# Two of five probability chunks turned by VectorE and DRAM instead of TensorE, and attended one step later

## What was changed

Chunks 2 and 3 of the five (the late chunks) are no longer turned by TensorE. VectorE turns their 32x32 blocks into a new tile, one DMA stores that tile to DRAM (512 KB), and four DMAs read it back with the blocks in their turned places. ScalarE and GpSimd split the result into high and low part at the start of the next step, and TensorE multiplies it with the values in the next step, between the halves of the query projection. Only the last step keeps all five chunks on TensorE. The transposes of the next queries move ahead of the attention products. ScalarE and VectorE take several of their tasks in another order, and wq and wo of the next group are loaded in four parts each over several steps rather than whole.

```diff
+LATE = 2
+LATE_CHUNKS = range(KC - 1 - LATE, KC - 1)
+EARLY_CHUNKS = [*range(KC - 1 - LATE), KC - 1]
...
+        prob_turned = at("prob_turned", 93184, [P, D // PAGE, LATE, QH, PAGE], F32)
...
+        prob_rows = nc.dram_tensor("prob_rows", (P, D // PAGE, LATE * QH * PAGE), F32, kind="Internal").ap()
...
+        def late(t):
+
+            return t[:, KC - 1 - LATE:KC - 1, :].rearrange("p c n -> p (c n)")
...
+            def load_wq(g, w, which):
+                for c in which:
+                    if c == 2 and g > 0:
+                        sp.wait_ge(s_wqd, g * 64 + 32)
+                    sp.dma_start(wq_in[w][:, c], ap["wq"][g, :, c]).then_inc(s_wqd, 16)
+
+            def load_wo(g, w, which):
+                for h in which:
+                    if g > 0 and h > 0:
+                        sp.wait_ge(s_wod, g * 64 + h * 16)
+                    sp.dma_start(wo_in[w][:, h], ap["wo"][g, :, h]).then_inc(s_wod, 16)
+
+            def bounce_late(n):
+
+                sp.wait_ge(s_lt, n)
+                sp.dma_start(prob_rows.rearrange("q j n -> q (j n)"),
+                             prob_turned[:].rearrange("p j c h b -> p (j c h b)")).then_inc(s_ls, 16)
+                sp.wait_ge(s_ls, 16 * n)
+                sp.wait_ge(s_pv, n)
+                for j in range(D // PAGE):
+                    sp.dma_start(f32(late(pTl))[cut(j, PAGE)].rearrange("a (i n) -> a i n", i=D // PAGE),
+                                 prob_rows[:, j].rearrange("(i a) n -> a i n", a=PAGE)).then_inc(s_ld, 16)
...
-                    load_wq(g + 1, 1 - w)
...
+                for b in range(2, B):
+                    n = g * B + b
+                    if not last and b < 4:
+                        load_wq(g + 1, 1 - w, (2 * b - 4, 2 * b - 3))
+                    load_kv(g, b, b % 2, n)
+                    load_mask(b, b % 2, n)
+                    if g == 0:
+                        store_xs(b, xs_of[b % 2])
                     else:
-                        load_xs(b, u, n)
-
-                for u in (0, 1):
-                    load_step(2 + u, u)
+                        load_xs(b, b % 2, n)
+                    bounce_late(n - 1)
+                    if not last and b >= 4:
+                        if b == 4:
+                            sp.wait_ge(s_wo, g * B + 1)
+                        load_wo(g + 1, 1 - w, (b - 4,))
                 if not last:
-                    sp.wait_ge(s_wo, g * B + 1)
...
                         load_xs(u, u, n)
+                        bounce_late(n - 1)
+                else:
+                    bounce_late(G * B - 1)
...
+            def late_lo(n):
+                gp.wait_ge(s_lh, n)
+                gp.tensor_tensor(late(pTl), f32(late(pTl)), f32(late(pTh)), ALU.subtract).then_inc(s_ll, 1)
...
+                if not is_step(n, 1):
+                    late_lo(number(gp, n - 1))
...
+            def late_hi(n):
+
+                act.wait_ge(s_ld, n * (16 * (D // PAGE)))
+                copy(late(pTh), f32(late(pTl))).then_inc(s_lh, 1)
...
-                copy(v[u][0][:, KC - 1, :], ps[:, 5, D:2 * D])
-                values(n, u)
+                copy(v[u][0][:, KC - 1, :], ps[:, 5, D:2 * D]).then_inc(s_vnh, 1)
+
+            def square_queries(n):
                 act.wait_ge(s_q, n + 1)
                 act.activation(junk[:, 0:QH, :].rearrange("p h d -> p (h d)"), ps[:, 4, :], ACT.Square).then_inc(s_sq, 1)
 
...
-                attended(n)
+                if not is_step(n, 1):
+                    late_hi(number(act, n - 1))
                 for h in range(QH):
                     act.wait_ge(s_s[h], n)
                     act.activation(prob[:, h, :], prob[:, h, :], ACT.Exp, bias=neg_max[:, h:h + 1], scale=-1.0,
                                    accum_out=row_sum[:, h:h + 1]).then_inc(s_e, 1)
                 if last:
+                    attended(n)
                     x2_hi(0)
                     x2_hi(1)
                     w3_hi(0)
                 else:
+                    project(n, 1 - u)
                     keys(n)
-                    project(n, 1 - u)
-                for c in range(KC):
-                    if c == KC - 1 and wq_split_late(g, b):
+                    attended(n)
+                    values(n, 1 - u)
+                    if wq_split_late(g, b):
                         act.wait_ge(s_xsl, B)
-                        split_wq(g + 1, 1 - w, (0, 1))
-                    act.wait_ge(s_ptt, n * KC - (KC - 1 - c))
-                    copy(pTh[:, c, :], ps[:, c % 4, :]).then_inc(s_pth[c], 1)
+                        split_wq(g + 1, 1 - w, (0,))
+                    square_queries(n)
+                for k, c in enumerate(early_chunks(last)):
+                    act.wait_ge(s_ptt, turns_of(n, k))
+                    copy(pTh[:, c, :], ps[:, k % 4, :]).then_inc(s_pth, 1)
+                if wq_split_late(g, b):
+                    split_wq(g + 1, 1 - w, (1,))
...
-                dve.wait_ge(s_vh, n + 1)
+                dve.wait_ge(s_vnh, n + 1)
...
+            def turn_late(n):
+
+                dve.wait_ge(s_pn, n * QH)
+                for k, c in enumerate(LATE_CHUNKS):
+                    ins = dve.transpose(prob_turned[:, :, k].rearrange("p j h b -> p h j b"),
+                                        prob[:, :, cut(c)].rearrange("p h (j b) -> p h j b", b=PAGE))
+                ins.then_inc(s_lt, 1)
...
-                attended(n)
                 inverse(2)
                 inverse(3)
                 if last:
+                    attended(n)
                     x2_lo(0)
                     x2_lo(1)
                 else:
                     rope_k(n, shifted(b, 1), 1 - u)
+                    turn_late(n)
+                    attended(n)
                     rope_q(n, shifted(b, 1))
-                for c in range(KC):
-                    if c == KC - 1 and wq_split_late(g, b):
-                        split_wq(g + 1, 1 - w, (0,))
-                    dve.wait_ge(s_pth[c], n)
-                    lo(pTl[:, c, :], ps[:, c % 4, :], pTh[:, c, :]).then_inc(s_ptl, 1)
+                for k, c in enumerate(early_chunks(last)):
+                    dve.wait_ge(s_pth, turns_of(n, k))
+                    lo(pTl[:, c, :], ps[:, k % 4, :], pTh[:, c, :]).then_inc(s_ptl, 1)
+                if wq_split_late(g, b):
+                    split_wq(g + 1, 1 - w, (0,))
...
+            def late_cols(c):
+
+                return [late(t).rearrange("p (i c h b) -> p c h i b", c=LATE, h=QH, b=PAGE)[:, c - LATE_CHUNKS[0]]
+                        for t in (pTh, pTl)]
...
-                    project_q(next_w, next_xs)
-
-
-                def turn(c):
+                    project_q(next_w, (0, 1), next_xs)
+
+                if not is_step(n, 1):
+                    pe.wait_ge(s_ll, n - 1)
+                    for c in LATE_CHUNKS:
+                        ins = mm3(ps[:, 6, :], both(v[1 - u], c), late_cols(c), False, c == LATE_CHUNKS[-1])
+                    ins.then_inc(s_pv, 1)
+                if not last:
+                    project_q(next_w, (2, 3), next_xs)
+
+                chunks = early_chunks(last)
+
+                def turn(k):
                     for h in range(QH):
-                        if c == 0:
+                        if k == 0:
                             pe.wait_ge(s_pn, n * QH - (QH - 1 - h))
-                        ins = pe.transpose(ps[:, c % 4, cut(h)], prob[:, h, cut(c)], ident[:])
+                        ins = pe.transpose(ps[:, k % 4, cut(h)], prob[:, h, cut(chunks[k])], ident[:])
                     ins.then_inc(s_ptt, 1)
 
-                def attend(c):
-                    pe.wait_ge(s_ptl, n * KC - (KC - 1 - c))
-                    return mm3(ps[:, 6, :], both(v[u], c), both((pTh, pTl), c), c == 0, c == KC - 1)
-
-                for c in range(KC - 1):
-                    turn(c)
+                def attend(k):
+                    pe.wait_ge(s_ptl, turns_of(n, k))
+                    return mm3(ps[:, 6, :], both(v[u], chunks[k]), both((pTh, pTl), chunks[k]), k == 0, k == KC - 1)
+
+                for k in range(min(len(chunks), 4)):
+                    turn(k)
 
                 pe.wait_ge(s_otl, n)
                 pe.wait_ge(s_acc, n)
                 pe.wait_ge(s_wol, g * QH + QH)
                 project_out(1 - w if is_row(b, 0) and not is_step(g, 0) else w)
+                if not last:
+                    turn_queries(n)
                 pe.wait_ge(s_vl, n)
                 pe.wait_ge(s_vnl, n)
                 attend(0)
-                turn(KC - 1)
+                if last:
+                    turn(KC - 1)
                 attend(1)
                 if not last:
-                    turn_queries(n)
-                for c in range(2, KC):
-                    ins = attend(c)
-                ins.then_inc(s_pv, 1)
+                    turn_key(n)
+                for k in range(2, len(chunks)):
+                    ins = attend(k)
+                if last:
```

(61 more changed lines are left out.)

## The program it belongs to

```python
x = x + L0(x)          # gated MLP with per-batch adapters
x = x + L1(x)          # linear plus gated low-rank experts
x = x + L2(x)          # attention, below
x = x + L3(x)          # per-batch weight matrix
...
q = rope(rmsnorm(x @ Wq.T)); k = rope(rmsnorm(x @ Wk.T)); v = x @ Wv.T   # 32 query heads, 8 key heads, D = 128
k_all = concat([k_cache[block_table], k]); v_all = concat([v_cache[block_table], v])   # 512 + 128 keys
scores = einsum('bqhd,bkhd->bhqk', q, k_all) * SCALE
probs = softmax(where(valid, scores, -1e30))
o = einsum('bhqk,bkhd->bqhd', probs, v_all)
return o.reshape(b, s, 4096) @ Wo.T
```

## The kernel as it stood

| | |
|---|---|
| median of three runs | 1395.25 us (1394.26 to 1395.59) |
| the profiled execution, own time | 1393.62 us |
| its span | 1392.0 us |
| busy: TensorE (PE), VectorE (DVE), ScalarE (ACT), GpSimd (POOL) | 98%, 72%, 56%, 52% |
| chain that ended last | PE 90%, DVE 5% |
| DMA queues' packet time, dynamic by hardware | 33.1% of 16 engines' span |
| granted TensorE clock | 0.998 |
| one attention step, from its first score matmul to that of the next step | 1005.82 to 1022.59, 16.77 us |
| in that step: GpSimd ends the fourth normalisation | 1013.85 |
| in that step: GpSimd's rotated key is ready | 1020.26 |
| ACT high half of one 128x512 chunk, mean | 603 ns |
| DVE low half of one 128x512 chunk, mean | 679 ns |
| SyncE, spacing of two DMA issues behind each other | about 0.53 us (1011.42, 1011.95, 1012.48) |

### One profiled run, no edit

The page is one execution under the profiler, slowest core; times in us unless marked ns, Lnnn a source line. Parts: engine busy times, 40 slices in busy tenths (PEclk is TensorE's granted clock), DMA queues, the critical chain, the costliest instruction groups (busy, mean ns, idle before and its releaser), DMA issues.

```text
span 1392.0 us, 24621 instructions
## 1 busy us (share of the span) xinstructions
PE 1369.8 (98%) x7744; PEld 1188.9 (85%) x7744; DVE 1005.6 (72%) x2232; ACT 779.5 (56%) x1624; POOL 721.5 (52%) x906
## 2 busy tenths in 40 slices
PE   8999999999999999999999999999999999999998
PEld 6888877788888888888888888888888888888886
DVE  4544422877787877887778877877887778777776
ACT  4644311465665666566666655665666666655564
POOL 0333145376565555556655665565556555655533
PEclk9999999999999999999999999999999999999999
DMA  8666576143244223333443343224322433332324
GB/s 189 215 223 226 198 264 201 35 116 101 70 138 109 71 70 116 101 70 73 121 113 77 77 119 101 70 71 116 101 70 71 118 107 81 78 75 75 98 79 182
DMA packets 213942, 159.54 MB, mean 115 GB/s; under 512 B 143446, under 2 KB 188119, under 8 KB 208599
## 3 DMA queue, kind: packets, MB, share of 16 engines
q1 hardware_dynamic: 209752, 124.82, 33.1%
q0 software_dynamic: 4096, 33.56, 7.0%
HBM read 152.04 MB, written 39.86 MB: 138 GB/s over the span
## 4 chain that ended last, share of the span: by engine, by line
PE 90%; DVE 5%; issue 1%; ACT 1%; POOL 1%; DMA 1%; SPq 0%; DVEq 0%; POOLq 0%; ACTq 0%
PE ps L1221 25%; PE ps L1223 25%; PE ps L1222 25%; PE ps L1479 10%; PE ps L1401 2%; PE ps L1238 1%; DVE w_lo L885 1%; PE ps L1405 1%; DVE wq_lo L885 0%; ACT b_up L647 0%; POOL prob L628 0%; PE ps L1315 0%; PE ps L1314 0%; DVE prob L1149 0%; DMA xT<-in_xT 0%
## 5 line engine op out<-in xcount | busy, mean ns | idle before, releaser
L628 POOL TENSOR_SCALAR prob<-prob,row_inv 128x640 f32<-128x640 f32 x256 | 202.0, 802 | 364.3 <-DVE row_inv L1157 359.5
L838 ACT ACTIVATE prob<-prob,neg_max 128x640 f32<-128x640 f32 x256 | 212.7, 831 | 128.3 <-DVE neg_max L1149 128.3
L647 ACT ACTIVATE pT_hi<-ps 128x512 fp32r<-128x512 f32 x320 | 170.5, 603 | 199.3 <-PE ps L1479 199.1
L1149 DVE CUSTOM_DVE_ANT_0 prob<-ps,row_mask,neg_scale 128x640 f32<-128x640 f32 x256 | 223.9, 883 | 55.4 <-PE ps L1223 50.3
L885 DVE TENSOR_TENSOR pT_lo<-ps,pT_hi 128x512 fp32r<-128x512 f32 x320 | 202.2, 679 | 39.7 <-ACT pT_hi L647 39.7
L1479 PE MATMUL ps<-ident,prob 128*128 128x128 f32 x1280 | 169.1, 275 | 3.2 <-POOL prob L628 3.2
L1479 PEld LDWEIGHTS ps<-ident,prob 128*128 128x128 f32 x1280 | 146.4, 140 | 29.6 <-POOL prob L628 4.8
L1221 PE MATMUL ps<-kT_hi,qT_hi 128*128 128x320 f32 x512 | 159.0, 311 | 1.2 <-POOL kT_lo L600 1.0
L1222 PE MATMUL ps<-kT_lo,qT_hi 128*128 128x320 f32 x512 | 158.7, 310 | 0.0
L1223 PE MATMUL ps<-kT_hi,qT_lo 128*128 128x320 f32 x512 | 158.6, 310 | 0.0
L553 POOL DMA_DIRECT2D kv_rows<-in_kv x128 | 62.6, 489 | 151.7 <-issue 108.0
(11 more groups left out here) (243 smaller groups left out, 3423.5 us busy)
## 6 DMA issues: line engine op xcount, KB each, us to landing
kv_rows<-in_kv POOLq DMA_DIRECT2D x128, 256.0 KB, 4.4
k_in<-kv_rows SPq DMA_DIRECT2D x256, 64.0 KB, 3.7
v_in<-kv_rows SPq DMA_DIRECT2D x64, 256.0 KB, 2.8
wq_in<-in_wq SPq DMA_DIRECT2D x8, 1536.0 KB, 8.1
row_mask<-mask_rows SPq DMA_DIRECT2D x64, 160.0 KB, 4.0
w_in<-in_w SPq DMA_DIRECT2D x9, 1024.0 KB, 5.9
wo_in<-in_wo SPq DMA_DIRECT2D x8, 1024.0 KB, 7.2
xs_even_hi<-xs_rows SPq DMA_DIRECT2D x28, 256.0 KB, 3.8
```

The source lines that it names most:

```text
L628: gp.tensor_scalar(prob[:, h, :], prob[:, h, :], row_inv[:, h:h + 1], 1.0, ALU.mult, ALU.mult).then_inc(s_pn, 1)
L647: return act.activation(out, in_, ACT.Copy)
L838: act.activation(prob[:, h, :], prob[:, h, :], ACT.Exp, bias=neg_max[:, h:h + 1], scale=-1.0, accum_out=row_sum[:, h:h + 1]).then_inc(s_e, 1)
L1149: dve.tensor_tensor_reduce(out=prob[:, h, :].rearrange("p (k n) -> p k n", k=2), in0=ps[:, bank:bank + 2, 0:KHALF], in1=row_mask[u][:].rea ...
```

## Forecast, written ahead of the run

TensorE was taken to bound the steps; its savings alone gave 1341 us. The loop through DRAM then made 16.3 us the likeliest step, 0.45 less in 63 steps: 28 us, so 1367 us, between 1337 and 1425.

## On the chip

The edit cost 2.2% of the run time.

| | before | with the change |
|---|---|---|
| median, us | 1395.38 (four runs, 1394.26 to 1395.59) | 1426.14 (four runs, 1425.36 to 1427.17) |
| ratio | | 1.0223, 95% interval 1.0205 to 1.0240 |
| span of the profiled execution, us | 1392.0 | 1424.8 |
| granted TensorE clock | 0.998 | 0.979 |

What follows compares the result with a forecast made beforehand.

Steps and rivals of the forecast that it cites:

- one step length, 16.3 us: Likeliest length of the changed steps: 0.45 us less in each of 63 steps, 28 us in all.
- TensorE's work: On TensorE, about 0.43 us for a chunk's four turns; two chunks fewer in 63 steps take off 54 us.
- The rotated key: Turning ahead of the rope products brings the key near 15.2 us into the step, holding it at about 16.1 us.
- The loop through DRAM: From normalised probabilities through turning, DRAM and both halves to the next normalisations: 15.9 us, some 16.3 with hand-overs.
- the strongest way to lose: DRAM round trip takes 8.5 us, the loop 17.3, the kernel 1428 us; chance of slower 0.33.
- The loads of wq and wo in parts: Smaller wq and wo loads change little, since the chain of waits shows no DMA above 1%.

## Review

### Why the prediction was wrong

The prediction said 1367 us and faster; the kernel took 1426.14 us, 2.2% slower than before.

**The main cause.** In the first group of eight steps SyncE has to store the split x of a batch as well. SyncE issues its transfers in program order, each after its own wait: the change put the store and reload of the turned probabilities behind the x store of the same round, and the x store waits for GpSimd's low half of x, which comes at the end of GpSimd's step. In one such step the turned chunks were ready at 370.7 us and their store was issued at 381.39. TensorE then stood still for about 7 us a step (42.9 us in six steps), waiting for them in the middle of its next step; and since GpSimd splits the late chunks first and the x of that step last, the late reload made the next x store late too, so the delay came back in each step. Six steps took 154.6 us in place of 100.5. With the x store put behind the round trip and all bytes kept, the kernel took 1370.78 us: that order costs 55 us, and without it the change is a gain of 24 us (the kernel before took 1395.03 us beside that run). The Trainium skill, in DMA: Bandwidth & Descriptors, section Anatomy of one DMA — SWDGE (gpsimd) path, says that DMA engines don't wait on semaphores and that any such wait happens on the issuing sequencer before dispatch. The trace agrees, here on SyncE's queue: a transfer whose own data was ready sat 10.7 us behind another's wait.

**The step that failed.** The prediction took one step length, 16.3 us, and multiplied its gain by 63 steps. It read the timeline of one late step (1005.82 to 1022.59 us of 1392) and did not ask what the first group, a branch of its own in the diff, does differently; the wait of the round trip behind the x store was put at nothing. In six steps of that group a step took 25.8 us in place of 16.3. The length itself was right for the other groups: 16.33 us measured from step 9 on. With the x store out of the way the whole came to 1370.8, within 4 us of the 1367.

**TensorE's work.** The prediction took 0.43 us off for each chunk no longer turned, 54 us in all. After the change the turns that stayed measured 0.44 us a chunk. That size was right.

**The rotated key.** The prediction said that the key, ready 15.2 us into the step, would hold a step near 16.1 us rather than the 15.9 that the turns alone give. The key's time was right: in a step from 1013.81 to 1030.18 us it was ready at 1029.05, 15.2 us in (timeline of POOL):

```profile
1028.68 0.37 POOL L634 TENSOR_SCALAR k_rot<-k_sum,rstd 128x128 f32<-128x128 f32 x1
```

The wait behind it was the right one but put at half its size, 0.2 us, and it has two parts: TensorE waits 0.21 us for the key and 0.21 us for its split halves, which together make 16.3 out of 15.9. A run with GpSimd's 1.18 us power replaced by a 0.20 us subtraction (again with the x store behind the round trip) took away the first wait and took 1357.87 us against 1370.78, 13 us less; the second wait was still there, so the earlier key did not shorten it.

**The loop through DRAM.** The prediction named this loop (turning, store, four loads, both halves, normalisation) as what sets the step, at 16.3 us, and a trip through DRAM of 8.5 us in place of 7.5 as the strongest way to lose, 1428 us. The step length came out right from the wrong mechanism. That the measured 1426 us lies so near the 1428 is luck as well: there each step would be 17.3 us, and measured from the second group on no step was longer than 16.6. These lines of ScalarE and GpSimd, from two later steps that follow each other, show the loop:

```profile
1013.97 1.06 ACT L692 ACTIVATE pT_hi<-pT_lo 128x1024 fp32r<-128x1024 f32 x1 [0.58 <-DMA pT_lo<-prob_rows]
```

```profile
1035.29 3.13 POOL L673 TENSOR_SCALAR prob<-prob,row_inv 128x640 f32<-128x640 f32 x4
```

In the first of them, turning ended at 1007.0 and the high half began at 1013.97, so the trip took 7.0 us, not 7.5; two transposes took 1.29, the high half 1.06 and the low half 2.41 instead of 1.4, 1.2 and 2.56. GpSimd then still waited 1.2 us for the inverse row sums. In the next step, whose store took 4.2 us to land, it did not wait (the second of the lines, which follows its low half), and that step was no longer (16.4 us). With the round trip made in the first step only, and the x store behind it, the kernel took 1371.24 us against 1370.78 with it, though 65 MB fewer were moved. So the loop isn't what sets the step, and the 0.4 us above 15.9 belong to the key and its split; that the two estimates fell so close together (16.1 and 16.3) hid which of them held.

**The loads of wq and wo in parts.** The prediction said that they change little. With each loaded whole again the kernel took 1426.95 us against 1426.14: right.

**The clock.** The granted clock fell from 0.998 to 0.979. The fall came with the idle time: the granted clock is 0.83 over the six slow steps, 0.50 (the 1.2 GHz level) in the 3.6 us from 392.4 us on, after 7 us of standing still, and 1.00 in group 0 with the x store moved. In the step of 26.0 us it accounts for about 2.8 us of the 9.7 by which it is longer than a later step, as TensorE's busy time grew from 16.2 to 19.0 us for about the same matmuls; the idle time is the other 7.

### What to carry to other kernels

A queue that issues transfers in program order is an engine like the others. Before a round trip is put into it, list which wait stands right ahead of it in every branch of the program, the first and last groups too, since one transfer that waits delays all behind it. When a step from one regime is multiplied by the number of steps, check the profile page's slices or a once-a-step mark for whether the others look alike. Where two estimated limits lie within a few per cent of each other, the measured length doesn't tell which holds; a run that takes one of them away does.

### What the runs showed of the hardware

Moving 65 MB more through DRAM in 62 more round trips (a 512 KB store and four 128 KB loads each) raised the packet time of the hardware queues from 34.8% to 48.4% of the engines' span and left the kernel's time the same within the spread of its runs (1371.24 us without them, 1370.78 with them). The store landed 2.6 us and each load 2.8 us after its issue (medians). GpSimd's power of 128x5 elements took 1.18 us, a subtraction in its place 0.20. After TensorE had stood idle for 6.96 us, matmuls of 128x512 took 0.63 us instead of 0.40, at a granted clock of 0.50 (392.4 to 396 us); from 396 to 399 us, 3.6 us after the work had begun again, it was 0.96.
